# Attention of a two-layer kernel: eight slots per pair with three pairs overlapped, the rope's mixed tile stacked per head, and one of two normalisations on ScalarE

## The diff under test

- The step of a pair has eight slots instead of twelve. The drain of a pair's softmax (the last transposes, values, projections) falls into the first slots of the step after the next, so three pairs are in work at once; the rope of a pair's second half moves to slot 0 of the following step. There are ten steps, the last of five slots.
- The mixed query tile's products are stacked per head: for each head 64 rows of the cosine product above 64 rows of the sine product. `cos_sin` writes them in four instructions of 64 partitions, and `rope_step` takes one matmul of 64 columns per head for them. The folded weights get the matching layout and lose their zero blocks, and with them the memsets and three of the copies of a fold.
- `rope_step` takes a half in one group, and there are six buffers of query tiles instead of three.
- `normalise` is split: VectorE takes the reciprocal and head 0, ScalarE multiplies head 1. The reciprocal comes ahead of `maxima` of the next unit.

```diff
@@ -52,7 +52,7 @@
 PW = 2 * D + 2 * CQ + 2 * C + 2 * D
 PR = 2 * 2 * CQ + 2 * C
 GOFF = KD * 2 * CQ
-FOFF = GOFF + 2 * JT * P
+FOFF = GOFF + 2 * JT * C
 FW = FOFF + D
 NEG = -3.0e38
...
             w_h = [lsb(f"att_w_h{i}", [P, GOFF], F32R) for i in range(2)]
             w_l = [lsb(f"att_w_l{i}", [P, GOFF], F32R) for i in range(2)]
 
-            qr = [lsb(f"qr{i}", [P, 2, 512]) for i in range(JT)]
-            gap = lsb("att_gap", [P, 8192])
+            qr = [lsb(f"qr{i}", [P, 2, 512]) for i in range(2 * JT)]
+            gap = lsb("att_gap", [P, 8192 - JT * 1024])
             fo = [lsb(f"att_f{i}", [P, D]) for i in range(2)]
...
@@ -1075,58 +1076,87 @@
             return w[:, k * 2 * CQ + j * P:k * 2 * CQ + (j + 1) * P]
 
         def g_of(w, j):
-            return w[:, GOFF + j * P:GOFF + (j + 1) * P]
-
-        Q_AT = {0: 1, 1: 2, 4: 3, 5: 4, 7: 5}
+            return w[:, GOFF + j * C:GOFF + (j + 1) * C]
+
         J_OF = (0, 2, 1)
-        EARLY = 11
-        R_AT = {2: (0, 1), 3: (2,), 8: (3, 4), 9: (5,)}
-        QH_AT = {6: 0, 10: 1}
-
-        Q3_AT = {m: n for n, m in Q_AT.items()}[JT]
-
-        def q_here(n, i, do_q):
-
-            return do_q and n in Q_AT and not (isinstance(i, int) and i == 0 and Q_AT[n] == 1)
-
-        def f_here(n, i, do_q):
-
-            return do_q and n == F_AT and not (isinstance(i, int) and i == 0)
-
-        def w_here(n, i, do_q):
-
-            return do_q and n in W_AT and not (isinstance(i, int) and i in (0, NPAIR - 1))
-
-        def early(n, i, do_q):
-
-            return do_q and n == EARLY and not (isinstance(i, int) and i == NPAIR - 1)
-        F_AT, W_AT = 3, {2: 0, 6: 1}
+        Q_AT, FIRST_Q_AT = {1: 1, 2: 2, 3: 3, 5: 4, 6: 5}, {1: 2, 4: 3, 5: 4, 6: 5}
+        COS_AT, FIRST_COS_AT = {0: (0, None), 1: (1, None), 2: (2, 0), 3: (2, 1), 4: (3, None), 5: (4, None), 6: (5, 0), 7: (5, 1)}, {1: (2, None), 4: (3, None), 5: (4, None), 6: (5, 0), 7: (5, 1)}
+        NEXT_Q_AT, R_AT, FIRST_R_AT = 7, 4, 2
+        Q_OUT_AT, LAST_Q_OUT_AT, F_AT, W_AT = 5, 1, 4, {1: 0, 4: 1}
         WPARTS, WSTEP = 2, GOFF // 2
-        LAG = 2
-        SLOTS = 10 + LAG
-        VALUES_AT = {2 * b + 2 + LAG: b for b in range(B)}
-        PROJECT_AT = {2 * b + 3 + LAG: b for b in range(B)}
-        NU = NT
-
-        def run_pairs(slot, eng, first, tail):
-
-
-
-
-            for n in range(SLOTS):
+        NU, LAST_SLOTS = NT, 5
+        Q3_AT = {m: n for n, m in FIRST_Q_AT.items()}[JT]
+        Q_LOW_AT, LAST_Q_LOW_AT = {5: 0, 7: 1}, {1: 0, 3: 1}
+        TURNED, VALUES, PROJECTED, ADDED = 2, 4, 5, 6
+
+        class Lap:
+
+            def __init__(self, i, b, loads, first=False, softmax=True, rest=True, q=True, more=True):
+                self.i, self.b, self.loads, self.first = i, b, loads, first
+                self.softmax, self.rest, self.q, self.more = softmax, rest, q, more
+
+            def unit(self, n, lag):
+
+                if n >= lag:
+                    return (self.i - 1, 1 - self.b, n - lag) if self.softmax else None
+                return (self.i - 2, self.b, n - lag + NU) if self.rest else None
+
+            def batch(self, n, lag):
+
+                at = self.unit(n, lag)
+                return None if at is None or at[2] % 2 else (at[0], at[1], at[2] // 2)
+
+            def q_tile(self, n):
+                return (FIRST_Q_AT if self.first else Q_AT).get(n) if self.q else None
+
+            def cos_tile(self, n):
+                return (FIRST_COS_AT if self.first else COS_AT).get(n) if self.q else None
+
+            def rope(self, n):
+
+                if self.q and n == (FIRST_R_AT if self.first else R_AT):
+                    return self.i, self.b, self.loads, 0
+                return (self.i - 1, 1 - self.b, None, 1) if self.softmax and n == 0 else None
+
+            def q_out(self, n):
+
+                if self.q and n == Q_OUT_AT:
+                    return self.i, self.b, 0
+                return (self.i - 1, 1 - self.b, 1) if self.softmax and n == LAST_Q_OUT_AT else None
+
+            def q_low(self, n):
+
+                if self.q and n in Q_LOW_AT:
+                    return self.i, self.b, 0, Q_LOW_AT[n]
+                return (self.i - 1, 1 - self.b, 1, LAST_Q_LOW_AT[n]) if self.softmax and n in LAST_Q_LOW_AT else None
+
+            def weights(self, n):
+                return W_AT.get(n) if self.more and not self.first else None
+
+            def projection(self, n):
+                return self.q and n == F_AT and not self.first
+
+        def run_laps(slot, eng, first, last):
+
+            for n in range(NU):
                 if n in first:
                     first[n]()
-                slot(n, 0, 0, 1, False, True)
-            with eng.Fori(0, (NPAIR - 2) // 2) as ii:
+                slot(n, Lap(0, 0, 1, first=True, softmax=False, rest=False))
+            for n in range(NU):
+                slot(n, Lap(1, 1, 1, rest=False))
+            with eng.Fori(0, (NPAIR - 4) // 2) as ii:
                 for h in range(2):
-                    for n in range(SLOTS):
-                        slot(n, ii * 2 + (1 + h), (1 + h) % 2, ii + (1 + h), True, True)
-            for n in range(SLOTS):
-                slot(n, NPAIR - 1, (NPAIR - 1) % 2, NPAIR // 2, True, True)
-            for n in range(SLOTS):
-                if n in tail:
-                    tail[n]()
-                slot(n, NPAIR, NPAIR % 2, NPAIR // 2 + 1, True, False)
+                    for n in range(NU):
+                        slot(n, Lap(ii * 2 + (2 + h), h, ii + 2))
+            for i in (NPAIR - 2, NPAIR - 1):
+                for n in range(NU):
+                    slot(n, Lap(i, i % 2, i // 2 + 1, more=i < NPAIR - 1))
+            for n in range(NU):
+                slot(n, Lap(NPAIR, 0, None, q=False, more=False))
+            for n in range(LAST_SLOTS):
+                if n in last:
+                    last[n]()
+                slot(n, Lap(NPAIR + 1, 1, None, q=False, more=False, softmax=False))
 
         with nc.Block() as block:
             @block.sync
...
@@ -1252,19 +1281,17 @@
                     pe.wait_ge(s_pw[b], 32 * (i // 2 + 1))
                     for k in range(KD):
                         if i:
-                            pe.wait_ge(s_fcp, 7 * (i - 1) + k + 1)
+                            pe.wait_ge(s_fcp, 4 * (i - 1) + k + 1)
                         for h in range(2):
                             last = nc.tensor.matmul(bank[2 + k][:, h * CQ:(h + 1) * CQ], wq_of(b, h, k),
                                                     wkq_of(b, h), start=True, stop=True)
                         last.then_inc(s_f, 1)
                     if i:
-                        pe.wait_ge(s_fcp, 7 * i)
-                    for j in range(2 * JT):
-                        bk, o = (bank[4], j * P) if j < 4 else (bank[7], (j - 4) * P)
-
-                        src = (j % 2) * 2 * CQ + (j // 2) * P
-                        nc.tensor.matmul(bk[:, o:o + P], pr[b][:, src:src + P],
-                                         pr[b][:, 4 * CQ:4 * CQ + 2 * C], start=True, stop=True)
+                        pe.wait_ge(s_fcp, 4 * i)
+                    for g in range(2 * JT):
+                        h = (0, 0, 0, 1, 1, 1)[g]
+                        nc.tensor.matmul(bank[4][:, g * C:(g + 1) * C], pr[b][:, g * P:(g + 1) * P],
+                                         pr[b][:, 4 * CQ + h * C:4 * CQ + (h + 1) * C], start=True, stop=True)
                     for h in range(2):
                         last = nc.tensor.matmul(bank[7][h * C:(h + 1) * C, D:2 * D], wkv_of(b, h),
                                                 wo_of(b, h), start=True, stop=True, skip_group_check=True)
...
@@ -1359,27 +1386,29 @@
                             m += 1
                     last.then_inc(s_q, 1)
 
-                def rope_step(i, b, loads, ns):
-
-                    c, first = ns[0] // JT, ns[0] % JT == 0
-                    if first:
+                def rope_step(i, b, loads, c):
+
+                    if c == 0:
                         pe.wait_ge(s_g[b], loads * 16)
-                    if first and not (isinstance(i, int) and i + c == 0):
+                    if not ((isinstance(i, int) and i == 0) and c == 0):
                         pe.wait_ge(s_ql, i * 2 + c)
+                    whole = [c * JT + m for m in range(JT) if J_OF[m] != 1]
+                    mixed = [c * JT + m for m in range(JT) if J_OF[m] == 1][0]
                     for w in range(2):
-                        pe.wait_ge(s_cs, i * 12 + (2 * ns[-1] + w + 1))
-                        for n in ns:
-                            j = J_OF[n % JT]
-                            cols = (slice(0, C), slice(0, P), slice(C, P))[j]
-                            last = nc.tensor.matmul(bank[2][cols, :], g_of(w_raw[b], 2 * j + w)[:, cols],
-                                                    qr[n % JT][:, w, :], start=(first and w == 0),
```

(216 more changed lines are left out.)

8 lines of the change are left out of this document (4 added, 4 removed).

## The computation

```python
def _L1_xattn_ref(hidden_q, kv_c, Wq, w_kc_q, w_kc_kv, W_qr, W_kr, Wo):
    DIM_Q, H, K, D_C, D_CQ, R = (256, 16, 128, 64, 192, 64)
    ...
    q_hk = (hidden_q @ Wq.T).reshape(Bv, Sv, H, K)
    q_big = jnp.einsum('bshk,hkq->bshq', q_hk, w_kc_q)
    sin_q, cos_q = _rope_tables(Sv, D_CQ)
    q_big = _apply_rope(q_big, sin_q[None, :, None, :], cos_q[None, :, None, :])
    sin_k, cos_k = _rope_tables(Lv, D_C)
    kv_r = _apply_rope(kv_c, sin_k[None], cos_k[None])
    q_r = jnp.einsum('bshq,hqr->bhsr', q_big, W_qr)
    k_r = jnp.einsum('bld,hdr->bhlr', kv_r, W_kr)
    scores = jnp.einsum('bhsr,bhlr->bhsl', q_r, k_r)
    attn = jax.nn.softmax(scores, axis=-1)
    ctx_c = jnp.einsum('bhsl,bld->bhsd', attn, kv_r)
    ctx_lat = jnp.einsum('bhsd,hkd->bhsk', ctx_c, w_kc_kv)
    ctx = ctx_lat.transpose(0, 2, 1, 3).reshape(Bv, Sv, H * K)
    return ctx @ Wo.T
...
x = x + jnp.tanh(g_xattn[0]) * _L0_xattn_ref(ctx_512, _layernorm(x), ...)
x = x + jnp.tanh(g_ffn[0]) * _L0_ffn_ref(_layernorm(x), ...)
x = x + jnp.tanh(g_xattn[1]) * _L1_xattn_ref(_layernorm(x), ctx_512, ...)
x = x + jnp.tanh(g_ffn[1]) * _L1_ffn_ref(_layernorm(x), ...)
```

## The kernel as it stood

| | |
|---|---|
| time, median of 3 runs | 597.77 us (593.84 to 600.09) |
| profiled execution: time | 597.82 us |
| profiled execution: span | 595.1 us |
| TensorE busy | 524.3 us, 88% of the span |
| VectorE busy | 415.7 us, 70% |
| ScalarE busy | 292.3 us, 49% |
| GpSimd busy | 156.9 us, 26% |
| chain that ended last | PE 69%, DVE 14%, ACT 7%, issue 4%, DMA 4%, POOL 2% |
| first and last `maxima` (L1798) | start at 236.0 and 472.0 us |

### One profiled run, no edit

How to read it: one execution, slowest core, us unless ns; L and a number is a source line. 1 busy time by engine, 2 the same in 40 slices (tenths; PEclk the granted TensorE clock), 3 DMA queues, 4 the chain that set the end, 5 groups by cost and what they waited for, 6 DMA issues and landing times.

```text
span 595.1 us, 8974 instructions
## 1 busy us (share of the span) xinstructions
PE 524.3 (88%) x2762; PEld 381.4 (64%) x2762; DVE 415.7 (70%) x1101; ACT 292.3 (49%) x752; POOL 156.9 (26%) x153
## 2 busy tenths in 40 slices
PE   6787999998989988999999999999998976399970
PEld 3664788776768855666666666667665644278850
DVE  5998679974665686868686877868776876833324
ACT  3744744454564533646555454637364733045540
POOL 1032467644454602000000000101000005626660
PEclk9969999998989999999999999999999888579995
DMA  7669322321413186232140415140004601234416
GB/s 251 218 217 326 121 80 80 98 64 57 131 53 101 41 275 203 98 110 94 51 147 9 164 35 167 35 167 0 0 2 174 268 1 62 85 105 127 138 45 211
DMA packets 41875, 68.62 MB, mean 115 GB/s; under 512 B 4387, under 2 KB 31981, under 8 KB 41584
## 3 DMA queue, kind: packets, MB, share of 16 engines
q1 hardware_dynamic: 39584, 63.99, 32.2%
q0 software_dynamic: 2256, 4.20, 2.2%
HBM read 40.65 MB, written 29.49 MB: 118 GB/s over the span
## 4 chain that ended last, share of the span: by engine, by line
PE 69%; DVE 14%; ACT 7%; issue 4%; DMA 4%; POOL 2%; SPq 0%; DVEq 0%; POOLq 0%; ACTq 0%
PE bank L1356 10%; PE bank L1374 10%; PE bank L749 8%; PE bank L1407 5%; PE bank L1397 5%; PE bank L936 5%; PE bank L1418 5%; PE bank L774 3%; PE bank L1388 3%; PE bank L952 2%; PE bank L1389 2%; PE bank L1257 2%; DVE hid L710 2%; PE bank L1266 2%; POOL xn_slots L886 2%
## 5 line engine op out<-in xcount | busy, mean ns | idle before, releaser
L1561 ACT ACTIVATE silu<-bank,negm 128x256 f32<-128x256 f32 x128 | 59.7, 475 | 32.4 <-DVE negm L1798 32.2
L1569 ACT ACTIVATE probsT<-bank 128x512 f32<-128x512 f32 x64 | 38.4, 600 | 66.5 <-PE bank L1397 66.5
L1231 POOL TENSOR_TENSOR att_w_l<-att_w_raw,att_w_h 128x384 fp32r<-128x384 f32 x16 | 16.2, 1018 | 181.8 <-ACT att_w_h L1585 181.8
L1374 PE MATMUL bank<-qr,att_w_raw 128*64 128x512 f32 (+1 forms) x192 | 61.9, 605 | 2.5 <-DVE qr L1784 1.3
L671 POOL TENSOR_TENSOR ffn_w_l<-ffn_raw,ffn_w_h 128x512 fp32r<-128x512 f32 x30 | 39.0, 1301 | 56.9 <-ACT ffn_w_h L683 56.9
L695 ACT ACTIVATE hid_h<-hid 128x512 fp32r<-128x512 f32 x30 | 19.0, 633 | 62.7 <-DVE hid L710 43.0
L1798 DVE TENSOR_REDUCE negm<-bank 128x2 f32<-128x512 f32 x64 | 43.8, 686 | 6.6 <-PE bank L1389 5.6
L1806 DVE TENSOR_SCALAR hid<-silu,rden 128x256 f32<-128x256 f32 x128 | 45.2, 395 | 2.3
L1397 PEld LDWEIGHTS bank<-ident,hid 128*128 128x128 f32 x256 | 29.3, 142 | 26.6 <-issue 19.2
L1812 DVE SCALAR_TENSOR_TENSOR x<-bank,tg,x 128x512 f32<-128x512 f32 x32 | 23.8, 744 | 30.1 <-PE bank L1418 30.1
L1397 PE MATMUL bank<-ident,hid 128*128 128x128 f32 x256 | 40.9, 283 | 4.5 <-ACT probsT L1569 2.1
(11 more groups left out here) (223 smaller groups left out, 1274.6 us busy)
## 6 DMA issues: line engine op xcount, KB each, us to landing
xn_slots<-blank SPq DMA_DIRECT2D x8, 2048.0 KB, 8.5
ffn_raw<-in_w_ffn SPq DMA_DIRECT2D x30, 256.0 KB, 2.6
pair_w<-in_pair_w SPq DMA_DIRECT2D x8, 768.0 KB, 5.4
moe_w<-in_w_moe SPq DMA_DIRECT2D x1, 6144.0 KB, 18.2
folds<-att_w_raw SPq DMA_DIRECT2D x6, 896.0 KB, 7.1
att_w_raw<-folds SPq DMA_DIRECT2D x12, 384.0 KB, 3.3
moe_x<-xn_slots SPq DMA_DIRECT2D x31, 128.0 KB
ffn_raw<-in_w_ffn SPq DMA_DIRECT2D x30, 128.0 KB, 2.2
```

The lines of the kernel that those rows point to most:

```text
L1374: last = nc.tensor.matmul(bank[2][cols, :], g_of(w_raw[b], 2 * j + w)[:, cols], qr[n % JT][:, w, :], start=(first and w == 0), stop=(not f ...
L1561: last = nc.scalar.activation(ex[u % 2][:, h, :], bank[4 + u % 2][:, h * S:(h + 1) * S], ACT.Exp, bias=negm[:, u % 2, h:h + 1], accum_out= ...
```

## Timing with the edit

The kernel now needs 2.8% less time.

The changed kernel takes 578.58 us (median of 5 runs, 576.01 to 579.41) against 596.4 us for the kernel before (median of 5 runs, 593.84 to 600.09); the ratio is 0.9717, 95% interval 0.9674 to 0.9759, so it is faster by 14 to 19 us. The profiled execution took 576.01 us with a span of 574.2 us (before: 597.82 and 595.1 us).

A forecast was written before the change was run, and what follows sets the result against it. The prediction took TensorE to bound the attention stage, busy 29.69 of 30 us. It summed 597.8 - 14.5 (mixed tile) - 4 (ends) - 1 (folding) + 2 (waits) to about 580 us, between 572 and 589.

The forecast's parts named there:

- The price of the mixed tile: TensorE, rope: two matmuls of 64 columns side by side take about 0.97 us, saving 0.9 us in each of 16 halves.
- As long as the other two still keep up: Attention's middle stretches: shortening TensorE's stream shortens the run if VectorE (22.6 of 30 us busy) and ScalarE (16.4 to 17.2) follow.
- VectorE's price: VectorE per pair: eight mixed-tile instructions instead of four, +2.7 us, against -3.3 us for normalisations given up: no change.
- The strongest way to slower: Softmax: normalisation on two engines ends last by 0.5 us in 64 units, 32 us, about 610 us; slower 0.03.
- The ends: First and last pair: rope's second half and drain, moved into following slots, fill TensorE's idle time; 4 us saved.
- The folding: Weight folding: three ScalarE copies fewer per pair and smaller fold matmuls give perhaps 1 us.
- the allowance for waits: Changed loop: 2 us added for new waits at uneven slots.

## Afterwards

### Why the prediction was near in time, and which of its steps failed

**Main cause.** The gain is the mixed rope matmul of half the width on TensorE, and it came only in the eight-slot loop. With these matmuls 128 columns wide again, everything else of the change kept, the kernel took 594.66 us instead of 578.58 and a pair 31.47 us instead of 29.05: a loss of 16.1 us by the medians, 14 us by the ratios to the kernel before (0.9949 and 0.9717). With the stacked tile put alone into the old twelve-slot loop, the same narrow matmuls gained nothing: 599.57 us, ratio 1.0033. So the parts do not add: the rest of the change without the narrow matmuls is worth about 3 us, the stacked tile without the rest nothing, both together about 17 us.

**The price of the mixed tile: right.** The prediction took 0.9 us off each of 16 halves, 14.5 us. From one start to the next, the mixed tile of a half went from 1.77 to 0.86 us, the mean of twelve halves in the middle, and 16 times 0.91 us is 14.5 us. The whole tiles beside it became 0.1 us shorter in each half as well. The Trainium skill, in "TensorE: Matmul & The Clock Gate", Part 3 on packing small matmuls, says that matmuls at different tile positions of the array run side by side. The trace agrees: the two heads' mixed matmuls of 64 columns took 0.86 us together, two of 128 columns 1.92 us where they were made wide again.

**"As long as the other two still keep up": it held, but not for the reason given; this is the step that failed.** The prediction judged VectorE by its busy time per pair, found that the products added about what the normalisation gave up, and booked the overlapped slots as a few microseconds at the two ends. By that sum the stacked tile in the old loop should have gained about as much: VectorE had 27.6 us of work there in a period of 32.24 us. It gained nothing, because VectorE's work has a place as well as a size. In the old loop two slots in a row hold only scores and query tiles for TensorE, and last 2.06 and 1.86 us (scores start at 330.41, 332.47 and 334.33 us in the trace of before), while VectorE has maxima, products, normalisations and a residual add to do in that stretch. Already before the change it was full there. Busy time by eighths of a period before (PE, PEld, DVE, ACT, POOL):
```profile
330.41:334.43 4.02, 4.02 (x23) 3.45 (x22) 3.83 (x7) 1.03 (x4) 0.00 (x0) 1.00 1.04 365
334.43:338.45 4.02, 4.02 (x23) 2.16 (x22) 3.81 (x11) 2.02 (x8) 0.00 (x0) 1.00 0.01 4
...
354.52:358.54 4.02, 4.02 (x23) 2.28 (x22) 0.82 (x4) 0.98 (x2) 0.00 (x0) 1.00 0.00 0
```
VectorE has 3.8 of 4.02 us in the first two eighths and 0.82 us in a later one; its mean over the period, 24.70 of 32.15 us, hides both. Of the four extra instructions of a pair, two fell into the full part, and all four products of that half took 2.83 us there. TensorE then waited 1.63 us a pair, most of it for normalisations that came behind them, and what the rope had saved (1.43 us) was gone. Two repairs inside the old loop made it worse: with one head's normalisation also moved to ScalarE it took 606.62 us, and ScalarE waited up to 2.73 us for a reciprocal behind the products; with the four products spread over two slots it took 608.33 us, as the rope came to wait for the products, 0.85 and 1.61 us in the two halves of a pair. So in none of the three forms tried could the old loop use the narrow matmuls; whether another order of the old loop could is open.

In the changed loop the slots hold like work, and the time from scores to scores is 3.07, 3.61 and 3.09 us, and 4.77 us in the slot with the rope (277.85, 280.92, 284.53, 287.62 and 292.39 us). There VectorE's two products a slot fit, and TensorE is busy in 29.05 of 29.05 us. VectorE is not emptier there. The first four eighths of a period after, same columns:
```profile
288.16:291.79 3.63, 3.63 (x23) 1.68 (x23) 3.57 (x8) 1.90 (x6) 0.00 (x0) 1.00 0.00 0
291.79:295.42 3.63, 3.63 (x25) 2.85 (x20) 1.19 (x5) 2.56 (x6) 0.00 (x0) 1.00 0.64 209
295.42:299.05 3.63, 3.63 (x24) 2.53 (x22) 3.62 (x8) 2.96 (x10) 1.01 (x1) 1.00 1.04 348
299.05:302.69 3.64, 3.64 (x23) 3.25 (x22) 3.52 (x8) 2.43 (x9) 0.00 (x0) 1.00 0.25 80
```
It has 3.5 to 3.6 of 3.63 us in three of them, and still TensorE does not wait. So a full stretch of the helper is no loss by itself; it is one when TensorE's next work waits for something at its end. That the place of the products decides this is shown by putting the four products of a half into one slot of the new loop (with both normalisations on VectorE): 610.17 us, against 581.64 us with them spread, and TensorE's scores wait 1.65 us in each half. Which part of the new loop makes the room (equal slots, six query-tile buffers, the drain moved into the following pairs) was not tried apart.

**VectorE's price was a little small.** The prediction counted +2.7 us a pair for the mixed tile, from the 0.68 us that one product lasts. Products of 128 partitions overlap and follow one another at 0.60 us, those of 64 do not, and two mixed tiles of 2.83 instead of 1.20 us are +3.3 us. VectorE's whole work went from 24.70 to 23.8 us a pair all the same, and ScalarE's came out as forecast, 20 of 29.05 us.

**The strongest way to slower** was a normalisation chain on two engines that ends last. In the changed kernel it does not: ScalarE's head waits 26.4 us for the reciprocal in 120 us of the loop, and TensorE was still busy throughout. In the old loop, beside the stacked tile, the same split did cost time: 606.62 us against 599.57 us. In the new loop the split is worth little: with both heads on VectorE a pair took 29.80 instead of 29.05 us and the kernel 581.64 us, ratio 0.9719, against 0.9717 with the split.

**The ends: wrong in sign.** 4 us were booked for work that moves into idle time of the first and last pair. TensorE's idle time there grew instead, from 7.5 to 11.0 us: between the first rope step and the second one of pair 1 it rose from 2.1 to 6.8 us, and between the second rope step of pair 7 and the last projection it fell from 5.5 to 4.2 us. One wait of the first pair's mixed matmuls for VectorE's products is most of what the first stretch gained in idle time:
```profile
222.13 1.08 PE L1404 MATMUL bank<-qr,att_w_raw 128*64 128x512 f32 x4 [3.59 <-DVE qr L1826]
```
Of the 19.5 us that the attention lost between its first rope step and its last projection, six middle periods have 18.6, and the two ends about 1 us together, though four of the sixteen narrow mixed tiles lie in them.

**The folding and the allowance for waits: small misses.** The folding was to give 1 us; the first rope step of the attention starts 0.44 us earlier. 2 us were allowed for new waits; the idle time of TensorE in the middle periods fell instead, from 0.31 to 0.15 us a pair (a single wait of 0.87 us in six periods).

**Not in the sum at all: the order of TensorE's work.** Beside the rope, a pair lost another 1.07 us: the projections take 2.76 instead of 3.36 us from their starts to the next start, the transposes 3.19 instead of 3.47, and the idle time and the values 0.1 to 0.2 us less each. The same instructions cost less when something else follows them: a projection in the trace of before takes 0.67 us up to the next start with scores behind it (329.74 to 330.41 us) and 1.06 us with the rope behind it (351.63 to 352.69 us). Over the six middle periods this is 6.5 us, the idle time included, which made up for the ends and the folding. That the time came out within 2 us of the forecast is in part luck, as these misses cancelled.

### What to carry to other kernels

Ask of a helper engine not only how busy it is per loop, but how busy it is in the stretch where the new work lands, and what the bounding engine waits for at the end of that stretch: cut one period into eighths, read each engine there, and then read the waits. A saving on the bounding engine that lengthens another one's work ahead of such a wait can vanish whole. Here evening out the loop helped, and shaving the helper in the old loop did not. Test such a change by putting each part alone into the old kernel and taking each part alone out of the new one; parts that enable one another show only in both.

### What the runs showed of the hardware

In the kernel before with the stacked tile alone, VectorE's products of 64 partitions start 0.69 to 0.71 us apart (338.81, 339.50, 340.21, 340.92 us), those of 128 partitions 0.60 us apart (336.29, 336.89 us), though each lasts 0.68 to 0.69 us:
```profile
336.29 0.69 DVE L1790 TENSOR_TENSOR qr<-bank,cosq 128x512 f32<-128x512 f32 x1 [0.18 <-PE bank L1352]
336.89 0.68 DVE L1790 TENSOR_TENSOR qr<-bank,sinq 128x512 f32<-128x512 f32 x1
...
338.81 0.68 DVE L1784 TENSOR_TENSOR qr<-bank,cosq 64x512 f32<-64x512 f32 x1
339.50 0.68 DVE L1784 TENSOR_TENSOR qr<-bank,sinq 64x512 f32<-64x512 f32 x1
```
So a mixed tile costs VectorE 2.83 us instead of 1.20, more than twice as much. The Trainium skill, in "VectorE: DVE Perf Modes", section "Two Vector instructions with no wait between them", says that an instruction whose input or output starts in another quadrant (32 partitions) than the last one in the same memory begins only when all earlier ones have finished. The trace agrees: the four products alternate between the lower and the upper 64 partitions of their output and do not overlap.
